# Scatter stage of a two-layer graph network: sums trailing by a group, indices four groups ahead, the mask of the types' high digits on ScalarE

### What does this kernel compute?

```python
h = relu(layernorm(x))
# layer 0: row, col = src, dst
x_col = h[col]
neigh = x_col * sigmoid(x_col @ Wa_w + Wa_b)
aggr = segment_sum(neigh, row, num_segments=12500)
x = x + tanh(h @ Wn_w + Wn_b + (aggr @ Wg_w + Wg_b))
# layer 1: scores of (h[src], h[dst], emb_rel[type]), softmax over the edges of each dst,
# weighted sum of h[src], plus h @ loop_weight
...
```

### What does the change do?

TensorE and VectorE handle the sums one group later than before (`sum_up(h - 1)`, `add(h - 2)`), with a last call behind each loop. `wide` and `high` get four buffers, and their loads wait for the matrices of four groups before. The mask `pick` is made by ScalarE as relu(1 - |type_row - high|) in two activations at the head of each group. `src_tiles` is held in bfloat16 instead of float32.

```diff
-        wide = c.sb("m_wide", [P, 2, W * P], BF16)
+        wide = c.sb("m_wide", [P, RING, W * P], BF16)
...
-        high = c.sb("m_high", [STACK, 2, W * P], BF16)
+        high = c.sb("m_high", [STACK, RING, W * P], BF16)
...
             def bring(i, r):
-                g, s = RING * i + r, r % 2
-                wait(sp, members, g - 1)
-                wait(sp, picks, g - 1)
-                sp.dma_start(wide[:, s], group(dsts, g).partition_broadcast(P)).then_inc(wide_in[s], 16)
-                sp.dma_start(high[:, s], group(highs, g).partition_broadcast(STACK)).then_inc(wide_in[s], 16)
+                g = RING * i + r
+                wait(sp, members, g - RING + 1)
+                wait(sp, picks, g - RING + 1)
+                sp.dma_start(wide[:, r], group(dsts, g).partition_broadcast(P)).then_inc(wide_in[r], 16)
+                sp.dma_start(high[:, r], group(highs, g).partition_broadcast(STACK)).then_inc(wide_in[r], 16)
...
         def _(dve):
-            def matrices(g, s, i):
+            def matrices(g, r, i):
+                s = r % 2
                 wait(dve, summed, g - 1)
...
-                wait(dve, ranked, g - 1)
-                dve.tensor_scalar(pick[:, s], high[:, s], k.type_row[:, 0:1], None, ALU.is_equal).then_inc(picks, 1)
...
-                    if sums and not (isinstance(h, int) and h == 0):
-                        add(h - 1, (r - 1) % 2)
+                    if sums and not (isinstance(h, int) and h < 2):
+                        add(h - 2, r % 2)
...
                     choose(i, r)
-                    add(RING * i + r - 1, (r - 1) % 2)
+                    add(RING * i + r - 2, r % 2)
+            add(RING * SUMS - 2, 0)
             add(RING * SUMS - 1, 1)
...
         def _(pe):
...
-                    if sums:
-                        sum_up(i - LAG, r)
+                    h = RING * (i - LAG) + r
+                    if sums and not (isinstance(h, int) and h == 0):
+                        sum_up(h - 1, (r - 1) % RING)
...
                 for r in range(RING):
-                    sum_up(i, r)
+                    sum_up(RING * i + r - 1, (r - 1) % RING)
+            sum_up(RING * SUMS - 1, RING - 1)
...
         def _(act):
+            def mask(i, r):
+                g = RING * i + r
+                act.wait_ge(wide_in[r], 32 * (i + 1))
+                wait(act, ranked, g - 1)
+                act.activation(pick[:, r % 2], high[:, r], ACT.Abs, scale=-1.0, bias=k.type_row[:, 0:1]).then_inc(apart, 1)
+                act.wait_ge(apart, g + 1)
+                act.activation(pick[:, r % 2], pick[:, r % 2], ACT.Relu, scale=-1.0, bias=k.ones[0:STACK, 0:1]).then_inc(picks, 1)
...
                 for r in range(RING):
+                    mask(i, r)
                     send(i, r)
...
-                k.src_tile = q.sb("src_tiles", [P, ITEMS])
+                k.src_tile = q.sb("src_tiles", [P, ITEMS], BF16)
```

More of the change, by code:

```diff
@@ L874, in stage_messages0 @@
         chunks = back[:].rearrange("p r q (j d) -> p r (q j) d", j=2)
-        wide_in = [c.sem("m_wide_in0"), c.sem("m_wide_in1")]
+        wide_in = [c.sem(f"m_wide_in{r}") for r in range(RING)]
         members, hots, picks, ranked, read, spots, places, types, masked, summed, rowed, counted = (
@@ L878, in stage_messages0 @@
                                       "summed", "rowed", "counted"))
-        based = c.sem("m_based")
+        based, apart = c.sem("m_based"), c.sem("m_apart")
         landed = [c.sem(f"m_landed{r}") for r in range(RING)]
@@ L971, in _ @@
         def _(dve):
-            def matrices(g, s, i):
+            def matrices(g, r, i):
+                s = r % 2
                 wait(dve, summed, g - 1)
-                dve.wait_ge(wide_in[s], 32 * (i + 1))
-                dve.tensor_scalar(member[:, s].rearrange("p w e -> p (w e)"), wide[:, s], k.iota_p[:, 0:1], None,
+                dve.wait_ge(wide_in[r], 32 * (i + 1))
+                dve.tensor_scalar(member[:, s].rearrange("p w e -> p (w e)"), wide[:, r], k.iota_p[:, 0:1], None,
                                   ALU.is_equal).then_inc(members, 1)
@@ L1023, in step @@
                     g = RING * i + r
-                    matrices(g, r % 2, RING // 2 * i + r // 2)
+                    matrices(g, r, i)
                     h = RING * (i - LAG) + r
@@ L1085, in kinds, with sum_up @@
                     pe.matmul(both[:, s, t, TILES:], pick[:, s, t * P:(t + 1) * P], k.type_table[:], start=True, stop=True)
-            def sum_up(i, r):
-                h = RING * i + r
+            def sum_up(h, r):
                 pe.wait_ge(matches, h + 1)
```

### Where does the old version spend its time?

The page is one execution under the profiler, slowest core; times in us unless marked ns, Lnnn a source line. Parts: engine busy times, 40 slices in busy tenths (PEclk is TensorE's granted clock), DMA queues, the critical chain, the costliest instruction groups (busy, mean ns, idle before and its releaser), DMA issues. The chain is left out here.

```text
span 5355.3 us, 116018 instructions
## 1 busy us (share of the span) xinstructions
PE 3730.2 (70%) x23756; PEld 2774.8 (52%) x23757; DVE 3443.6 (64%) x10170; ACT 2635.2 (49%) x6674; POOL 3379.4 (63%) x3384
## 2 busy tenths in 40 slices
PE   1266666777777777777676477777777777777774
PEld 1255555666666666666665344444444444444442
DVE  3665556778777877777666655555555555555555
ACT  0121111334333433343574167777777777777774
POOL 2037777777777777777300177777777777777771
PEclk9587777999999999999998755555555555555555
DMA  3465434786688666666664533333333233333324
GB/s 111 115 162 132 117 89 123 194 197 162 159 197 197 170 158 157 160 160 159 161 177 131 126 79 77 76 80 75 75 76 77 75 78 75 74 74 79 75 74 108
DMA packets 573121, 647.90 MB, mean 121 GB/s; under 512 B 95985, under 2 KB 506674, under 8 KB 572664
## 3 DMA queue, kind: packets, MB, share of 16 engines
q1 hardware_dynamic: 401055, 397.11, 30.8%
q0 software_dynamic: 107328, 215.37, 15.4%
q10 hardware_dynamic: 64409, 32.54, 2.2%
HBM read 459.60 MB, written 197.85 MB: 123 GB/s over the span
## 5 line engine op out<-in xcount | busy, mean ns | idle before, releaser
L1163 POOL DMA_INDIRECT message_rows<-m_rows,m_place x1664 | 1728.4, 1039 | 564.5 <-issue 480.0
L1570 POOL DMA_INDIRECT g_rows<-h_rows,g_place x1664 | 1609.2, 967 | 582.9 <-issue 429.4
L1739 PE MATMUL g_ps<-g_rows,g_member 128*128 128x129 f32 x3328 | 1201.5, 494 | 450.7 <-DVE acc L1671 270.8
L1739 PEld LDWEIGHTS g_ps<-g_rows,g_member 128*128 128x128 f32 x3328 | 832.5, 311 | 744.2 <-issue 344.4
L1094 PE MATMUL m_ps_sum<-m_back,m_match 128*128 128x128 f32 x4992 | 681.4, 287 | 438.2 <-ACT m_match L1135 368.6
L1124 ACT COPY m_rows<-m_ps_rows 128x512 f32<-128x512 f32 x416 | 243.6, 586 | 1509.2 <-PE m_ps_rows L1077 899.1
L1094 PEld LDWEIGHTS m_ps_sum<-m_back,m_match 128*128 128x128 f32 x4992 | 603.6, 195 | 502.5 <-issue 391.5
L1809 ACT ACTIVATE g_member<-g_away,g_weight,g_minus 128x128 f32<-128x128 f32 x1664 | 819.9, 493 | 61.0 <-PE g_ps L1739 0.4
L1671 DVE SCALAR_TENSOR_TENSOR acc<-acc,g_shrink,g_ps 128x129 f32 x1664 | 577.6, 347 | 385.6 <-DVE acc L1671 194.6
L1804 ACT ACTIVATE g_away<-iota,dst_cols 128x128 f32<-128x128 f32 x1664 | 644.6, 387 | 0.0
L1019 DVE TENSOR_TENSOR sum_rows<-sum_rows,m_ps_sum 128x128 f32 x1248 | 358.8, 288 | 348.4 <-PE m_ps_sum L1094 149.0
(11 more groups left out here) (276 smaller groups left out, 4787.3 us busy)
## 6 DMA issues: line engine op xcount, KB each, us to landing
m_back<-message_rows SPq DMA_DIRECT2D x416, 387.0 KB
m_wide<-item_dst SPq DMA_DIRECT2D x416, 128.0 KB
g_wide<-item_dst SPq DMA_DIRECT2D x104, 512.0 KB
message_rows<-zero SPq DMA_DIRECT2D x392, 129.0 KB, 3.9
m_high<-item_high SPq DMA_DIRECT2D x416, 87.0 KB
message_rows<-m_rows,m_place POOLq DMA_INDIRECT x1664
g_rows<-h_rows,g_place POOLq DMA_INDIRECT x1664
pre_rows<-sum_rows ACTq DMA_DIRECT2D x14, 448.0 KB, 4.2
```

Of the source, the lines that this page charges most:

```text
L1163: pool.indirect_dma_start(k.table_d[:], bass.IndirectOffsetOnAxis(place[:, r, t:t + 1], 0), rows[:, r, t, :], None, bounds_check=SPOTS - 1 ...
L1570: pool.indirect_dma_start(rows[:, r, j, 1:D + 2], None, k.h1_d[:], bass.IndirectOffsetOnAxis(place[:, r, j:j + 1], 0)).then_inc(row_in[r], 16)
L1739: pe.matmul(ps[:, j % BANKS, 0:D + 1], member[:, j % SLOTS], rows[:, r, j, 0:D + 1], start=True, stop=True).then_inc(summed, 1)
```

### How fast was the old version?

| what | value |
|---|---|
| median of 3 runs | 5394.44 us (5392.3 to 5397.74) |
| profiled execution | 5357.08 us, span 5355.3 us |
| busy share of the span | PE 70%, DVE 64%, POOL 63%, ACT 49% |
| scatters L1163 on POOL | 1,664, busy 1728.4 us, mean 1039 ns, idle ahead of them 564.5 us |
| 1300 to 1900 us of the span: busy | PE 455.5, DVE 471.0, POOL 455.8, ACT 236.2 us of 600 |

### What happened to the run time?

New time over old: 0.9883, so faster.

The changed kernel takes 5331.77 us (median of 4 runs, 5325.38 to 5340.65) where the kernel before takes 5396.08 beside it: a ratio of 0.9883, 95% interval 0.9863 to 0.9902, so 64.3 us less.

A forecast was written before the change was run, and what follows sets the result against it. GpSimd's scatters were taken as the bound. Shorter holds and vanishing waits for places, 0.2 us a group over 416 groups, give about 60 us, the last sums perhaps 5 more: 5335 us, range 5270 to 5425.

The forecast's parts named there:

- GpSimd bounds the stage: From 1300 to 2500 us GpSimd's scatters set the pace, 5.47 us a group of four, with a floor of 5.13.
- The hold: VectorE comparisons with two SBUF operands hold GpSimd's scatters; 0.07 us a call, put at 0.045 after the change.
- ScalarE hides the mask: ScalarE takes two passes over 512 columns, about 0.6 us each, hidden because it waits much of the group.
- the 60 of the forecast: Gain on GpSimd's scatters: 0.2 us a group over 416 groups, less in the first quarter, about 60 us.
- the waits for places: GpSimd's waits for VectorE's places, 0.027 us a call, should nearly vanish.
- trailing sums and earlier indices: They remove waits of TensorE and VectorE that are mostly off GpSimd's path; no size of their own given.
- The 5 us for the last sums: The last sums, after the scatters end, may give 5 us more.
- The way to a slower kernel: VectorE's back-to-back comparisons hold a call about 0.6 us every group; group 5.7 us, kernel about 5460; slower by over 0.2%: 0.23.

### Why was the prediction right, and where it was not?

The main cause. GpSimd's scatters set the pace of the stage, four to a group, and the change makes them pass faster: their busy and idle time together fell from 2292.9 to 2240.1 us, 34.0 us by shorter calls and 18.8 us by less idling. The calls were long because VectorE held them. When the comparisons of the loop were made to read one operand from PSUM, and nothing else was touched, the mean hold of a scatter (its duration less the 0.975 us of an undisturbed one, from 1300 to 2500 us, the steady stretch) fell from 0.0745 to 0.0075 us and the old kernel by 60.5 us. Both halves of the change take part: the mask on ScalarE alone took 19.6 us off the calls and 0.5 us off the idling, all the rest without it (later sums, four index buffers, `src_tiles` in bfloat16) took 12.3 us off the calls and 26.6 us off the idling.

The rest of the 64.3 us measured is not found in the traces and stays open: the stage ended 47.7 us earlier, the unchanged stages behind it took 16 us longer, and the traced execution of the old kernel was 35 us shorter than any of its runs beside the change.

The forecast was 5335 us and the measured time 5331.8. It was right for these reasons:

- GpSimd bounds the stage. It does before, and it does after: with the holds taken out of the changed kernel too, the time fell further, to 0.9838 of the old kernel from 0.9883, and GpSimd idled only 3.8 us in the whole stage beyond the 0.30 us that it takes ahead of every scatter. TensorE's 70% busy share told nothing of this; what told it was GpSimd's idle time, nearly all of it its own issue gap.
- The hold, forecast to fall from 0.07 to 0.045 us a scatter, went from 0.0745 to 0.0466 in the steady stretch. The mask was the costly place: a scatter that began in it was held 0.416 us on average, through the comparison that followed. With the mask moved to ScalarE and nothing else, the hold fell to 0.0575 us and the kernel gained 34.5 us; with all but the mask it fell to 0.0640 us. Over the whole stage the busy time fell by 34.0 us, 0.020 a scatter, since the first quarter, without sums, has little of it (a mean hold of 0.0375 us before the change).
- ScalarE hides the mask, though its passes took 0.71 and 0.72 us, not the 0.6 taken from a copy out of PSUM. TensorE came to wait 42 us in the 1200 of the steady stretch for them.

The Trainium skill says in "SBUF — State Buffer", section "Who interferes with whom": "A DVE instruction with two SBUF inputs contends with a GpSimd instruction that reads SBUF" (DVE is VectorE). These scatters take their places from SBUF, and the traces agree: in the kernel before, a scatter that ran into the comparison against the tile digits or the low digits was held 0.185 us on average, and 0.002 us with one operand in PSUM.

That the number came so close is partly chance: by the traces the stage gives 48 to 53 us, not the 60 of the forecast, and the part of the change that the prediction put mostly off GpSimd's path gave more of it, alone, than the mask. It was wrong in these steps:

- The step that the waits for places, read as 0.027 us a scatter and so about half of the 60 us, would nearly vanish. The term was mis-sized. GpSimd idles about 0.30 us ahead of every scatter, and the 23.2 us in 1200 that the row puts down to places hold 44 such gaps, some 13 us. Idling beyond the 0.30 us came to 26.2 us over the whole stage, and that did nearly vanish, to 7.0 us; the row itself hardly moved (22.7 us). All idling of GpSimd fell by 18.8 us.
- The step that trailing sums and earlier indices remove waits "mostly off GpSimd's path". With the mask left on VectorE and all else changed, the kernel was 49.1 us faster (0.9906), and by its trace the scatters passed 38.9 us faster, against 20.1 us for the mask alone and 52.8 us for the whole change. Trailing sums alone gave 25.9 us; the rest came with the four index buffers and `src_tiles` in bfloat16, which were not separated. The loop of VectorE and TensorE was nearly as long as GpSimd's part (with the holds gone a group still took 5.30 us, where it had taken 5.47), so that GpSimd starved now and then; shortened, it left GpSimd 1.2 us of idling beyond its gaps instead of 26.2 (22.1 with the trailing sums alone), and calls became shorter as well, by 12.3 us in all. How the order of the sums shortens the holds was not taken apart. What the trace shows is that the comparison that follows the mask then waits for sums in some groups (43 times in 1200 us, where it never did), so that the two no longer always form one block, and that the hold under the mask fell from 0.416 to 0.231 us. By time the gains do not add (34.5 us for the mask alone, 49.1 without it, 64.3 together); by the traces of the scatters they nearly do.
- The 5 us for the last sums. From the last scatter to the last addition it took 243.4 us before and 243.9 us after.

The way to a slower kernel, that the comparisons back to back would act as one long hold, did not come about. A scatter that started 0.14 us into one of them was released at its end, though two more followed; the longest such hold in the steady stretch was 0.41 us. The danger lay elsewhere: with the mask on VectorE behind the adds, the holds were at their shortest for a kernel without PSUM operands (1010 ns a call) and the kernel slower by 0.4%, since TensorE waited 163.5 us in 1200 for the mask and GpSimd idled 72.4 us more.

### What carries over to other kernels?

When an engine's idle time is nearly all its own issue gap, it is the bound, and a spread in the durations of equal calls (0.98 to 1.6 us here) is time to be won: line up the long ones with what the other engines ran, to a tenth of a microsecond. Elementwise instructions with two SBUF operands beside indirect DMAs of GpSimd are worth an operand in PSUM: with three operands moved, the old kernel gained 60.5 us, about as much as by the whole change. A wait that a profile puts down to a late operand can hold the gap that stands ahead of every call anyway: take that off before pricing the wait. Where a second loop is nearly as long as the bound, price the removal of its waits as a gain of its own, and undo each part of a change alone before crediting one.

### What did the runs show of the hardware that was not expected?

- Which of the two began first decided whether a comparison held a scatter. In the changed kernel the comparison `match` of the sums (L1009, two SBUF operands) sometimes waits for earlier sums, so that nothing runs on VectorE just ahead of it. From 1300 to 2500 us, in 15 such cases it began 0.08 to 0.38 us before a scatter, and all 15 calls were lengthened, to 1.04 to 1.33 us; they ended some 0.85 us after the comparison. In 23 cases it began 0 to 0.40 us after the start of a scatter, and the call took 0.98 to 1.00 us. In three it began 0.01 to 0.05 us before: the scatter kept its 0.98 us, and the comparison took 0.60 to 0.63 us instead of 0.56. One of each of the first two kinds:

```profile
1814.35 0.56 DVE L1009 TENSOR_TENSOR m_match<-m_back,iota 128x384 f32<-128x384 f32 x1 [0.29 <-PE m_ps_sum L1093]
1814.61 1.15 POOL L1173 DMA_INDIRECT message_rows<-m_rows,m_place  x1 [0.31 <-issue]
...
1901.58 0.98 POOL L1173 DMA_INDIRECT message_rows<-m_rows,m_place  x1 [0.30 <-issue]
1901.70 0.56 DVE L1009 TENSOR_TENSOR m_match<-m_back,iota 128x384 f32<-128x384 f32 x1 [0.23 <-PE m_ps_sum L1093]
```

- The one-operand mask, which alone runs 0.34 us, held a scatter only 0.049 us on average once the comparison behind it read PSUM, and took longer itself: 0.62 us in one case beside a scatter, and 0.426 us in the mean of that kernel against 0.358 in the kernel before.
- Equal code took unequal time: the stages behind the scatters, the same in all eight kernels, went from 2477 to 2521 us in the eight traces, a spread of 44 us, so that a stage's own end tells more of a change than the span. The two traces with the whole change have the longest, 2519 and 2521 us, the other six 2477 to 2505; why is open.
